# Three patch blocks taken from the setup into the first pair's steps, and the shifted kernel's round trip on GpSimd's queue

## The chip, the cores and the metric

The kernel runs on one core of one Trainium2 chip. The metric is the device time of one execution in microseconds. The kernel before was timed three times: 2675.13, 2679.13 and 2679.56 us, the median is 2679.13. All rows come from one profiled execution of 2677.02 us.

## The reference, cut to what matters

64 images of 3 x 224 x 224 are cut into 8 x 8 patches of 2352 values each. A matrix turns every patch into a token of 128 values, which gets a bias and is multiplied by its position's embedding. A class token goes ahead of the 64 patch tokens, and 128 text tokens (an embedding with a short convolution) behind them: 193 rows for each of the 64 sequences. Four layers follow, each added to its input: attention with distances between points, a mixture of 64 experts with capacity 256, a state-space layer, and a mixture of 8 experts.

```python
patches = X.reshape(B, C, N_PATCHES, PATCH, N_PATCHES, PATCH)
patches = patches.transpose(0, 2, 4, 1, 3, 5).reshape(B, N_PATCHES * N_PATCHES, IN_D)
tokens = jnp.einsum('bpi,hi->bph', patches, W) + b
tokens = jnp.concatenate([cls, tokens], axis=1)
return tokens * pos_embed[None, :, :]
...
def step_fn(state, u_t):
    new = jnp.einsum('nm,bhm->bhn', Ab, state) + u_t[..., None] * Bb
    return (new, jnp.einsum('n,bhn->bh', c, new).real)
_, ys = jax.lax.scan(step_fn, init, jnp.moveaxis(u, 1, 0))
```

The scan of the state-space layer is linear and the same for all sequences, so the kernel computes its response to one impulse, a row of 194 values, once, and applies it as a matrix whose diagonals are constant (a Toeplitz matrix).

## The kernel before, in words

Four phases run one after the other, each a block with one program per engine, with a barrier of all engines between them: `setup_phase`, `token_phase`, `expert_phase` and `layer_phase`.

**The setup** turns all patches into tokens and prepares constants. The 4096 patches are 16 blocks of 256. A block is 19 chunks of 128 values deep: 19 matmuls of 128 x 128 by 128 x 256 that add up in one of two banks (`patches(i)`, line 275; each matmul stands twice in the rows, as float32 is passed in two records). DVE adds the bias, multiplies by the positions and writes `m.tok` (`tokens(i)`, line 351). Blocks are loaded into two buffers in turn, 2.4 MB each: the first two by ScalarE's queue, the others by SP's (lines 233 to 235), each as soon as the block two before it is multiplied. Between the blocks, TensorE and DVE do small steps in an order written out by hand. The last of these form the state-space kernel: eight doublings (line 326), each one group of matmuls that needs DVE's copies of the group before, with blocks 10 to 14 put behind the doublings 0, 2, 4, 6 and 7 (`BLOCK_AFTER`, line 264). Then a matmul gives the kernel row (line 337), DVE copies it and adds one value (lines 515 to 517), and block 15 is multiplied.

The Toeplitz matrix needs the kernel row shifted by one column in each partition. This goes over DRAM, on ScalarE's queue (lines 254 to 260): zeros are stored ahead of a scratch row `kpad`, then the kernel row behind them; when both have landed, two loads read 97 overlapping rows of 194 values each, every row starting one value further on (`hank`). TensorE waits for both loads (line 339), reverses the rows with a permutation matmul (line 341), and DVE copies the result into `m.toep` (line 520). Earlier on the same queue stand the load of `wd` and eight 1 MB stores that zero the expert scratch.

**The token phase** works through 32 pairs of sequences. Ahead of its loop, the first pair's steps run alone: the output bias over all rows (line 954), text embedding (`embed`, 956), transposes of the pair's tokens into rows (`tokens`, 957), the layer norm's transposes (`normed`, 958), four projections, each followed by a matmul that adds squares (959 to 961), values (962) and the first row scores (965). Between these steps TensorE waits for ScalarE, DVE or GpSimd. GpSimd waits for the output bias before it copies the first pair's patch tokens from `m.tok` (lines 651 to 655). SP loads the text indices `ybuf` (line 639) after some 60 semaphore increments; DVE makes one-hot columns of them (line 1158). The result of each pair is kept in `m.hres`, 97 partitions by 32 pairs by 512 values, first written by GpSimd's `residual_in` (line 660), pair by pair.

Of the kernel before, what the change touches and what calls it, by code (L numbers as in the profile page):

```python
# [10 lines left out]
ALU = mybir.AluOpType  # L11
# [8 lines left out]
HID = 128  # L20
# [8 lines left out]
GROUPS, GB = 8, 8  # L29
VOCAB = 125  # L30
# [94 lines left out]
def memory(nc, ctx):  # L125
# [9 lines left out]
    m.hres = sb("hres", [ROWS, PAIRS, TILES, HID])  # L135
# [26 lines left out]
def setup_phase(nc, m, d, ctx):  # L162
# [3 lines left out]
    with ExitStack() as own:  # L166
# [9 lines left out]
        NT = GB * NPATCH // 2  # L176
        ps = [own.enter_context(nc.psum_tensor(f"setup_ps{n}", [128, 512], F32)) for n in range(4)]
        tps = [own.enter_context(nc.psum_tensor(f"tok_ps{n}", [128, NT], F32)) for n in range(2)]
        wtok = sb("wtok", [128, KCH, 128]); pat = [sb(f"patches{n}", [128, KCH, NT]) for n in range(2)]
# [18 lines left out]
        hk = sem("hankel_loaded"); zz = sem("zero_row_set"); own_step = sem("setup_dve_step")  # L198
# [31 lines left out]
        def _(sp):  # L230
            for dst, src in loads:
                sp.dma_start(dst, src, allow_slow_non_contiguous=True).then_inc(ld, 16)
            for i in range(2, 2 * GROUPS):
                sp.wait_ge(mm[i % 2], i // 2)
                sp.dma_start(pat[i % 2][:, :, :], d["xpat"][i]).then_inc(loaded[i % 2], 16)

        @block.gpsimd
        def _(pool):
            nc.gpsimd.memset(zrow[:, :], 0.0).then_inc(zz, 1)
        @block.scalar  # L240
        def _(act):
# [12 lines left out]
            act.dma_start(d["kpad"][0:1, 0:SEQ], zrow[0:1, 0:SEQ]).then_inc(kst, 16)  # L254
            act.wait_ge(kern_ready, 1)
            act.dma_start(d["kpad"][0:1, SEQ:SEQ + SEQP], krow[:, :]).then_inc(kst, 16)
            act.wait_ge(kst, 32)
            for a in range(2):
                src = bass.AP(tensor=d["kpad"].tensor, offset=ROWS * (1 - a), ap=[[1, ROWS], [1, SEQP]])
                act.dma_start(hank[:, a, :], src).then_inc(hk, 16)  # L260
# [3 lines left out]
        BLOCK_AFTER = {0: 10, 2: 11, 4: 12, 6: 13, 7: 14}  # L264
# [7 lines left out]
        def _(pe):  # L272
# [65 lines left out]
            patches(15)  # L338
            pe.wait_ge(hk, 32)
# [6 lines left out]
        def _(dve):  # L346
# [171 lines left out]
            tokens(15)  # L518
# [7 lines left out]
def token_phase(nc, m, d, ctx):  # L526


    with ExitStack() as own:
# [63 lines left out]
        pos_read, slot_ready, scattered = sem("pos_read"), sem("slot_ready"), [sem(f"scattered{n}") for n in range(2)]  # L593
        own_t, own_f, own_b, own_c = sem("dve_text"), sem("dve_front"), sem("dve_back"), sem("dve_routing")
# [112 lines left out]

        @block.tensor
        def _(pe):
            T = nc.tensor  # L710
            pe.wait_ge(preset, PRESET)
# [241 lines left out]

            T.matmul(pb[0:ROWS, 1, 0:HID], lhsT=ones[0:1, 0:ROWS], rhs=m.bo_row[:, :], start=True, stop=True
                     ).then_inc(bob_mm, 1)
            embed(1)
            tokens(1)
            normed(1)
            for k in range(4):
                project(1, k)  # L960
                add_squares(1, k)
# [1261 lines left out]
```

## Time and profile before

| what | us |
|---|---|
| runs of the kernel (median of 3) | 2679.13 (2675.13 to 2679.56) |
| the profiled execution | 2677.02 |
| its span, first to last instruction | 2675.1 |
| TensorE busy, share of the span | 2356.3, 88% |
| DVE, ScalarE, GpSimd busy | 1849.0, 1043.5, 1594.7 |

Span and profiled execution differ by 1.9 us. A time in a row is counted from the span's start. PE is TensorE's matmuls, DVE is VectorE, ACT is ScalarE, POOL is GpSimd, SP is the engine that only issues DMAs; a q behind a name means that engine's instruction queue, where DMAs are issued. Busy shares are averages over four phases with different limits; the setup and the first pair's steps are the first 229 us.

### The profile page before, as it was taken

The numbers are of one execution on the slowest core, as the hardware profiler recorded it, in microseconds if no ns is written. First come the engines' busy times: TensorE is split into PE (matmuls) and PEld (weight loads), VectorE is DVE, ScalarE is ACT, GpSimd is POOL, SyncE is SP. The second block draws the span as 40 slices with busy tenths as digits, with TensorE's granted clock in tenths as the row PEclk, the third lists the DMA queues.
The fourth block names the chain that finished last, engine by engine and source line by source line (L and its number), as shares of the span: only waits on it lengthen the run. The fifth ranks groups of instructions, "written<-read, shape, count | busy, mean of one in ns | idle before, by whom it ended". The sixth has DMA issues, their size and how long they took to land. (4 is left out here: it accounts for less than half of the span.)

```text
span 2675.1 us, 46263 instructions
## 1 busy us (share of the span) xinstructions
PE 2356.3 (88%) x15022; PEld 1487.8 (56%) x15022; DVE 1849.0 (69%) x5215; ACT 1043.5 (39%) x2180; POOL 1594.7 (60%) x1004
## 2 busy tenths in 40 slices
PE   7877999999898889896471799999999999999998
PEld 6764555555555555554251455555555555555565
DVE  1313677777777777776232788888888888888752
ACT  0004555556556556553130233333333333333332
POOL 0000166666666666667416877877777877778621
PEclk9986999999999999998685799999999999999999
DMA  7930011110000000000570222122221222212211
GB/s 278 361 152 6 5 20 18 18 18 16 15 13 14 11 10 9 9 5 6 154 231 16 64 67 60 48 63 65 66 66 43 63 65 65 66 43 63 62 55 33
DMA packets 175098, 163.27 MB, mean 61 GB/s; under 512 B 114486, under 2 KB 162439, under 8 KB 167482
## 3 DMA queue, kind: packets, MB, share of 16 engines
q1 hardware_dynamic: 49826, 115.06, 12.4%
q0 software_dynamic: 114688, 23.11, 6.1%
q10 hardware_dynamic: 10520, 24.27, 2.3%
q8 instruction: 38, 0.62, 0.1%
q14 instruction: 26, 0.21, 0.0%
HBM read 128.46 MB, written 36.28 MB: 62 GB/s over the span
## 5 line engine op out<-in xcount | busy, mean ns | idle before, releaser
L1701 POOL DMA_INDIRECT s_gathered<-scratch_y,s_slots x256 | 568.1, 2219 | 53.9 <-issue 50.2
L678 POOL DMA_INDIRECT scratch_buf<-xf,slot_i x256 | 553.9, 2164 | 75.8 <-issue 74.8
L1922 ACT ACTIVATE s_silu<-s_gate_ps 128x388 f32<-128x388 f32 x512 | 252.5, 493 | 621.8 <-PE s_gate_ps L1823 621.2
L1823 PE MATMUL s_gate_ps<-s_xgT,tok 128*128 128x388 f32 x1024 | 428.6, 500 | 0.5
L1828 PE MATMUL s_up_ps<-s_x_expert,tok 128*128 128x388 f32 x1024 | 418.0, 490 | 10.7 <-POOL s_x_expert L1710 10.7
L2091 DVE TENSOR_TENSOR s_hidden<-s_silu,s_up_ps 128x388 f32<-128x388 f32 x512 | 281.8, 555 | 206.8 <-PE s_up_ps L1828 188.2
L1836 PE MATMUL s_moe_ps<-s_hidden,wd 128*128 128x388 f32 x1024 | 418.8, 491 | 0.0
L1188 DVE TENSOR_REDUCE minus_maxima<-scores 97x4 f32<-97x772 f32 x256 | 246.8, 964 | 117.5 <-PE scores L765 103.7
L1710 POOL TENSOR_TENSOR s_x_expert<-s_xgT,s_w_all 128x388 f32<-128x388 f32 x256 | 260.5, 1019 | 80.6 <-PE s_up_ps L1828 52.7
L1828 PEld LDWEIGHTS s_up_ps<-s_x_expert,tok 128*128 128x128 f32 x1024 | 194.8, 190 | 150.8 <-POOL s_x_expert L1710 11.9
L776 PE MATMUL scores<-q,k 32*97 32x194 f32 x2048 | 234.7, 346 | 47.9 <-DVE q L1197 36.4
L1836 PEld LDWEIGHTS s_moe_ps<-s_hidden,wd 128*128 128x128 f32 x1024 | 192.4, 190 | 147.3 <-DVE s_hidden L2091 15.3
L1043 ACT ACTIVATE probs<-scores 97x776 f32<-97x776 f32 x256 | 207.7, 811 | 130.0 <-PE scores L776 130.0
L1823 PEld LDWEIGHTS s_gate_ps<-s_xgT,tok 128*128 128x128 f32 x1024 | 178.3, 191 | 108.8 <-DVE s_hidden L2091 17.9
L765 PE MATMUL scores<-k,q 32*97 32x193 f32 x2048 | 234.6, 347 | 0.0
L776 PEld LDWEIGHTS scores<-q,k 32*97 32x97 f32 x2048 | 152.0, 160 | 133.1 <-issue 78.5
L281 PE MATMUL tok_ps<-patches,wtok 128*128 128x256 f32 x608 | 142.9, 397 | 24.0 <-DMA patches<-in_xpat 23.9
L765 PEld LDWEIGHTS scores<-k,q 32*97 32x97 f32 x2048 | 149.8, 161 | 0.3 <-issue 0.3
L1714 POOL TENSOR_TENSOR s_rstd<-s_var,s_nhalf 97x8 f32<-97x8 f32 x32 | 53.6, 1675 | 159.0 <-DVE s_var L1995 159.0
L662 POOL TENSOR_TENSOR hres<-h_sb,bo_all 97x512 f32 (+1 forms) x32 | 40.8, 1274 | 175.3 <-ACT h_sb L1003 175.3
L281 PEld LDWEIGHTS tok_ps<-patches,wtok 128*128 128x128 f32 x608 | 120.3, 200 | 42.7 <-issue 14.5
L672 POOL TENSOR_TENSOR rstd<-var_eps,nhalf 97x4 f32<-97x4 f32 x32 | 33.4, 1044 | 157.4 <-DVE var_eps L1219 157.4
(332 smaller groups left out, 4019.2 us busy)
## 6 DMA issues: line engine op xcount, KB each, us to landing
s_w_all<-scratch_buf SPq DMA_DIRECT2D x32, 1552.0 KB, 6.3
patches<-in_xpat SPq DMA_DIRECT2D x14, 2432.0 KB, 9.4
scratch_buf<-zrow ACTq DMA_DIRECT2D x8, 1024.0 KB, 33.2
x_rows<-scratch_buf SPq DMA_DIRECT2D x16, 512.0 KB, 5.1
scratch_y<-x_out ACTq DMA_DIRECT2D x16, 512.0 KB, 6.7
patches<-in_xpat ACTq DMA_DIRECT2D x2, 2432.0 KB, 16.1
scratch_buf<-xf,slot_i POOLq DMA_INDIRECT x256, 5.2
x_w<-in_w SPq DMA_DIRECT2D x16, 256.0 KB, 6.1
```

Of the source, the lines that this page charges most:

```text
L281: last = T.matmul(tps[n][:, :], lhsT=wtok[:, k, :], rhs=pat[n][:, k, :], start=(k == 0), stop=(k == KCH - 1))
L678: nc.gpsimd.indirect_dma_start(out=d["buf1"], out_offset=bass.IndirectOffsetOnAxis(ap=sli[:, n:n + 1], axis=0), in_=xf[:, n % TILES, :], i ...
L765: last = T.matmul(at[0:ROWS, hh, SEQ * qt:SEQ * qt + SEQ], lhsT=q_[rows, g, c:c + ROWS], rhs=k_[rows, g, HALF * b:HALF * b + SEQ], start=T ...
L776: last = T.matmul(at[0:ROWS, hh, HALF * kt:HALF * kt + HALF], lhsT=k_[rows, g, c:c + ROWS], rhs=q_[rows, g, HALF * b:HALF * b + HALF], sta ...
L1188: V.tensor_reduce(mp[:, e, :, 64 * e + MAXROW:64 * e + 64:32].rearrange("p t h -> p h t"), sview, AX_X, ALU.min).then_inc(m_ready, 1)
L1701: nc.gpsimd.indirect_dma_start(out=ga2[p][:, n, :], out_offset=None, in_=d["y1"], in_offset=bass.IndirectOffsetOnAxis(ap=sl2[p][:, n:n + 1 ...
L1710: nc.gpsimd.tensor_tensor(xe[e % NX][:, :], xgT[p][:, :], wB[p][:, e, :], ALU.mult).then_inc(xe_ready, 1)
L1823: T.matmul(g_ps[c][:, 0:COLS], lhsT=m.tok[:, at:at + 128], rhs=xgT[p][:, :], start=True, stop=True).then_inc(gate_mm, 1)
L1828: T.matmul(u_ps[c][:, 0:COLS], lhsT=m.tok[:, at:at + 128], rhs=xe[e % NX][:, :], start=True, stop=True).then_inc(up_mm, 1)
L1836: x = T.matmul(y_ps[:, 0:COLS], lhsT=m.wd[:, e, c, :], rhs=hh[k % 4][:, :], start=(k == 0), stop=(k == CHUNKS - 1))
L1922: A.activation(sg[k % 2][:, :], g_ps[k % 2][:, 0:COLS], ACT.Silu).then_inc(sg_ready, 1)
L2091: V.tensor_tensor(hh[k % 4][:, :], sg[k % 2][:, :], u_ps[k % 2][:, 0:COLS], ALU.mult).then_inc(h_ready, 1)
```

## The change

- Blocks 13, 14 and 15 are no longer multiplied in the setup. SP still loads 13 and 14 there, as soon as blocks 11 and 12 are multiplied, with semaphores of their own that live on. Block 15 is issued by ScalarE in the token phase when block 13 is multiplied.
- `BLOCK_AFTER` keeps three blocks: 10, 11 and 12 behind the doublings 0, 3 and 6.
- The patch weights and both patch buffers must outlive the setup. They are laid over the pairs from 9 on of `m.hres`, which grows to 128 partitions.
- In the token phase TensorE does block 13 first, ahead of its wait for the preset buffers; 6 chunks of block 14 behind the embedding and 13 behind the transposes of the tokens; two chunks of block 15 ahead of each of the four projections and two ahead of each squares matmul, and 3 ahead of the values. They add up in banks that the first pair does not use yet; DVE turns them into tokens between the second one-hot and the first maxima, and TensorE waits for that before the pairs start.
- The store of zeros, the store of the kernel row and the two loads of the shifted kernel are issued by GpSimd instead of ScalarE, the zeros at the start; each of the two loads has a semaphore of its own.

```diff
+BLOCK = GB * NPATCH // 2
+LATE = (13, 14, 15)
...
-    m.hres = sb("hres", [ROWS, PAIRS, TILES, HID])
+    kept = sb("hres", [128, PAIRS, TILES, HID])
+    m.hres = kept[0:ROWS, :, :, :]
+    late = kept[:, 8:, :, :].rearrange("p a j c -> p (a j c)")
...
+    m.late_loaded = [ctx.enter_context(nc.semaphore(f"late_patches_loaded{i}")) for i in LATE]
...
-            for i in range(2, 2 * GROUPS):
+            for i in range(2, LATE[2]):
                 sp.wait_ge(mm[i % 2], i // 2)
-                sp.dma_start(pat[i % 2][:, :, :], d["xpat"][i]).then_inc(loaded[i % 2], 16)
+                arrived = m.late_loaded[i - LATE[0]] if i in LATE else loaded[i % 2]
+                sp.dma_start(pat[i % 2], d["xpat"][i]).then_inc(arrived, 16)
 
         @block.gpsimd
         def _(pool):
             nc.gpsimd.memset(zrow[:, :], 0.0).then_inc(zz, 1)
+            pool.wait_ge(zz, 1)
+            pool.dma_start(d["kpad"][0:1, 0:SEQ], zrow[0:1, 0:SEQ]).then_inc(kz, 16)
+            pool.wait_ge(kz, 16)
+            pool.wait_ge(kern_ready, 1)
+            pool.dma_start(d["kpad"][0:1, SEQ:SEQ + SEQP], krow[:, :]).then_inc(kst, 16)
+            pool.wait_ge(kst, 16)
+            for a in range(2):
+                src = bass.AP(tensor=d["kpad"].tensor, offset=ROWS * (1 - a), ap=[[1, ROWS], [1, SEQP]])
+                pool.dma_start(hank[:, a, :], src).then_inc(hk[a], 16)
...
-        BLOCK_AFTER = {0: 10, 2: 11, 4: 12, 6: 13, 7: 14}
+        BLOCK_AFTER = {0: 10, 3: 11, 6: 12}
...
-            patches(15)
-            pe.wait_ge(hk, 32)
+            for a in range(2):
+                pe.wait_ge(hk[a], 16)
...
+        late_ps = (at[:, 2, 0:BLOCK], at[:, 3, 0:BLOCK], xb[:, 0:BLOCK])
...
-            pe.wait_ge(preset, PRESET)
+
+            def late_patches(n, chunks):
+                if chunks[0] == 0:
+                    pe.wait_ge(m.late_loaded[n], 16)
+                for k in chunks:
+                    last = T.matmul(late_ps[n], lhsT=m.wtok[:, k, :], rhs=m.pat[LATE[n] % 2][:, k, :],
+                                    start=(k == 0), stop=(k == KCH - 1), skip_group_check=True)
+                if chunks[-1] == KCH - 1:
+                    last.then_inc(late_mm, 1)
...
+            late_patches(0, range(KCH))
+            pe.wait_ge(preset, PRESET)
             T.matmul(pb[0:ROWS, 1, 0:HID], lhsT=ones[0:1, 0:ROWS], rhs=m.bo_row[:, :], start=True, stop=True
                      ).then_inc(bob_mm, 1)
             embed(1)
+            late_patches(1, range(0, 6))
             tokens(1)
+            late_patches(1, range(6, KCH))
             normed(1)
             for k in range(4):
+                late_patches(2, range(4 * k, 4 * k + 2))
                 project(1, k)
+                late_patches(2, range(4 * k + 2, 4 * k + 4))
                 add_squares(1, k)
+            late_patches(2, range(16, KCH))
             values(1)
...
             maxima_turned(1, 0)
+            pe.wait_ge(late_ready, len(LATE))
             passes(pe, body)
...
+            act.wait_ge(late_mm, 1)
+            act.dma_start(m.pat[LATE[2] % 2], d["xpat"][LATE[2]]).then_inc(m.late_loaded[2], 16)
             act.wait_ge(bob_mm, 1)
...
             one_hot(2)
+            late_tokens(0)
+            late_tokens(1)
+            late_tokens(2)
             maxima(1, 0)
```

## Rows read from the trace of the kernel before

**Rows 1.** Timeline of all engines, 157 to 206: start, duration, engine, line, operation.

```profile
173.81 0.15 DVE L517 TENSOR_TENSOR krow<-krow,dsc 1x1 f32<-1x1 f32 x1
173.99 0.22 ACTq L256 DMA_DIRECT2D scratch_kpad<-krow  x1
175.09 0.94 ACTq L260 DMA_DIRECT2D hank<-scratch_kpad  x2
...
186.27 0.32 POOL L643 MEMSET onehot<- 125x258 f32 x1 [183.71 <-POOLq L523]
...
190.44 11.81 SPq L639 DMA_DIRECT2D ybuf<-in_ytxt  x3
```

**Rows 2.** Timeline of TensorE in the setup's last third, idle before in brackets.

```profile
123.97 8.37 PE L281 MATMUL tok_ps<-patches,wtok 128*128 128x256 f32 x38
132.17 0.28 PE L328 MATMUL setup_ps<-vm,qw 128*128 128x2 f32 x2
...
133.91 0.39 PE L328 MATMUL setup_ps<-vm,qw 128*128 128x4 f32 x2 [0.90 <-DVE vm L511]
...
164.34 0.33 PE L328 MATMUL setup_ps<-vm,qw 128*128 128x66 f32 x2
...
172.86 0.49 PE L337 MATMUL setup_ps<-vm,bc 128*1 128x194 f32 x2
173.60 8.47 PE L281 MATMUL tok_ps<-patches,wtok 128*128 128x256 f32 x38 [0.25 <-DMA patches<-in_xpat]
183.64 0.90 PE L341 MATMUL setup_ps<-hank,cst 97*97 97x194 f32 x4 [1.57 <-DMA hank<-scratch_kpad]
```

**Rows 3.** Windows: length, busy us of PE, PEld, DVE, ACT, POOL; clock, DMA share, GB/s.

```profile
184.00:229.00 45.00, 22.74 (x52) 10.17 (x50) 6.12 (x21) 9.42 (x18) 5.19 (x10) 0.53 0.03 9
```

**Rows 4.** Timeline of TensorE in the first pair's steps.

```profile
194.07 1.23 PE L718 MATMUL work<-onehot,embt 125*128 125x258 f32 x2 [4.60 <-DVE onehot L1158]
...
203.25 0.91 PE L733 MATMUL work<-cst,xh 97*128 97x97 f32 x4 [5.35 <-ACT xh L1012]
204.74 1.66 PE L743 MATMUL work<-xT,wq 128*128 128x388 f32 x2 [0.58 <-ACT xT L1017]
...
229.00 0.64 PE L776 MATMUL scores<-q,k 32*97 32x194 f32 x2 [1.18 <-DVE q L1197]
```

**Rows 5.** DMA issues: count, KB each, median us to landing.

```profile
patches<-in_xpat SPq DMA_DIRECT2D x14, 2432.0 KB, 9.4
...
scratch_buf<-xf,slot_i POOLq DMA_INDIRECT x256, 5.2
...
s_gathered<-scratch_y,s_slots POOLq DMA_INDIRECT x256, 6.3
ybuf<-in_ytxt SPq DMA_DIRECT2D x32, 125.0 KB
...
hank<-scratch_kpad ACTq DMA_DIRECT2D x2, 73.5 KB
```

**Rows 6.** The page's costliest groups: busy us, mean ns of one, idle before.

```profile
L678 POOL DMA_INDIRECT scratch_buf<-xf,slot_i x256 | 553.9, 2164 | 75.8 <-issue 74.8
```

**Rows 7.** Windows of 5 us, for the granted clock (third number from the end).

```profile
180.00:185.00 5.00, 2.97 (x14) 2.06 (x12) 0.91 (x2) 0.00 (x0) 0.00 (x0) 1.00 0.04 14
185.00:190.00 5.00, 0.74 (x2) 0.40 (x2) 0.63 (x2) 0.28 (x1) 2.36 (x7) 0.64 0.01 2
...
270.00:275.00 5.00, 4.65 (x36) 2.24 (x32) 1.27 (x2) 2.01 (x4) 0.00 (x0) 0.50 0.00 0
```

**Rows 8.** Timeline of TensorE, early blocks behind small matmuls and behind a wait.

```profile
37.56 11.18 PE L281 MATMUL tok_ps<-patches,wtok 128*128 128x256 f32 x38
...
70.57 10.05 PE L281 MATMUL tok_ps<-patches,wtok 128*128 128x256 f32 x38 [4.11 <-DMA patches<-in_xpat]
```

**Rows 9.** Timeline of TensorE in pair 1's loop, a projection.

```profile
251.37 0.92 PE L743 MATMUL work<-xT,wq 128*128 128x388 f32 x2
```

**Rows 10.** The patch blocks' tile, its DMAs.

```profile
DMA to landing us min/median/max: 8.5/9.4/19.0
```

More of the change, by code:

```diff
@@ L134, in memory @@
     m.tok = sb("tok", [128, max(BATCH * NPATCH, E2 * 2 * EH2)])
-    m.hres = sb("hres", [ROWS, PAIRS, TILES, HID])
+    kept = sb("hres", [128, PAIRS, TILES, HID])
+    m.hres = kept[0:ROWS, :, :, :]
+    late = kept[:, 8:, :, :].rearrange("p a j c -> p (a j c)")
+    m.wtok = late[:, 0:KCH * 128].rearrange("p (k c) -> p k c", k=KCH)
+    m.pat = [late[:, KCH * (128 + BLOCK * n):KCH * (128 + BLOCK * (n + 1))].rearrange("p (k t) -> p k t", k=KCH)
+             for n in range(2)]
+    m.late_loaded = [ctx.enter_context(nc.semaphore(f"late_patches_loaded{i}")) for i in LATE]
     m.slots1 = sb("slots1", [ROWS, PAIRS, 2 * TILES], I32)
@@ L174, in sem @@
             return sems[-1]
-        NT = GB * NPATCH // 2
+        NT = BLOCK
         ps = [own.enter_context(nc.psum_tensor(f"setup_ps{n}", [128, 512], F32)) for n in range(4)]
         tps = [own.enter_context(nc.psum_tensor(f"tok_ps{n}", [128, NT], F32)) for n in range(2)]
-        wtok = sb("wtok", [128, KCH, 128]); pat = [sb(f"patches{n}", [128, KCH, NT]) for n in range(2)]
+        wtok, pat = m.wtok, m.pat
         emb = sb("emb", [VOCAB, 128]); cw = sb("cw", [128, 2])
@@ L197, in setup_phase @@
         ld = sem("setup_loaded"); zs = sem("scratch_zeroed"); kst = sem("kernel_stored")
-        hk = sem("hankel_loaded"); zz = sem("zero_row_set"); own_step = sem("setup_dve_step")
+        hk = [sem(f"hankel_loaded{a}") for a in range(2)]; kz = sem("kernel_pad_zeroed"); zz = sem("zero_row_set"); own_step = sem("setup_dve_step")
         exp_done = sem("step_size_ready")
@@ L253, in _ @@
             act.dma_start(d["y1"][SLOTS1:SLOTS1 + 128, :], zrow[:, 0:128]).then_inc(zs, 16)
[L254 to L260, printed above, removed]
             act.wait_ge(zs, 16 * (SLOTS1 // 2048 + 1))
             act.wait_ge(wdl, 16)
-        BLOCK_AFTER = {0: 10, 2: 11, 4: 12, 6: 13, 7: 14}
+        BLOCK_AFTER = {0: 10, 3: 11, 6: 12}
         doublings = []
@@ L517, in _ @@
             step(V.tensor_tensor(krow[:, 0:1], krow[:, 0:1], dsc[:, :], ALU.add), kern_ready, 1)
-            tokens(15)
             dve.wait_ge(toep_mm, 1)
@@ L593, in token_phase @@
         pos_read, slot_ready, scattered = sem("pos_read"), sem("slot_ready"), [sem(f"scattered{n}") for n in range(2)]
+        late_mm, late_ready = sem("late_patches_mm"), sem("late_tokens_ready")
         own_t, own_f, own_b, own_c = sem("dve_text"), sem("dve_front"), sem("dve_back"), sem("dve_routing")
@@ L1152, in variance, with late_tokens @@
                 step(ins)
+            def late_tokens(n):
+                dve.wait_ge(late_mm, n + 1)
+                V.scalar_tensor_tensor(
+                    out=m.tok[:, BLOCK * LATE[n]:BLOCK * LATE[n] + BLOCK].rearrange("p (b t) -> p b t", b=GB // 2),
+                    in0=late_ps[n].rearrange("p (b t) -> p b t", b=GB // 2), scalar=m.tokb[:, 0:1],
+                    in1=m.posT[:, None, 1:1 + NPATCH].broadcast_to([128, GB // 2, NPATCH]),
+                    op0=ALU.add, op1=ALU.mult).then_inc(late_ready, 1)
             def one_hot(f):
```

## The prediction

> **What bounds the kernel now.** I read the windows by stage first, then the timeline of the setup's last third, then the one of the first pair's steps, then the DMA issues and the clock. The four phases follow each other behind barriers: GpSimd's first instruction of the token phase starts at 186.27 us, released by the barrier of line 523 [rows 1]. What is cut ahead of that barrier therefore comes off the end one for one, as long as the later phases find nothing new to wait for.
>
> In the setup's last third TensorE is the bound: a patch block takes 8.20 us from start to start (123.97 to 132.17) and the steps of the state-space power sit between blocks [rows 2]. The last value of the kernel row is ready at 173.96 (173.81 + 0.15) [rows 1]; then comes the round trip over DRAM, and its matmul starts at 183.64, after 1.57 us of idle that ended with a DMA [rows 2]. So the round trip takes 9.65 us counted from its issue at 173.99 [rows 1], and block 15 (8.47 us from 173.60 [rows 2]) lies beside it.
>
> The first pair's steps are the opposite: from 184 to 229 TensorE is busy 22.74 of 45 us at a mean granted clock of 0.53 [rows 3]. It waits 4.60 us for the text indices, 5.35 us for the normed rows, and 0.58 us for ScalarE in each small step [rows 4]. The scores of pair 1 start at 229.00 [rows 4], 42.7 us after the barrier.
>
> **The change part by part.**
>
> *Blocks 13 and 14 leave the chain to the kernel row.* Between blocks 10 and 15 the steps are a matmul group, then DVE's copies. Block 13 takes 8.2 us with it. Block 14 stands between the last doubling (164.34) and the kernel's matmul (172.86), 8.52 us [rows 2]; in its place stands 0.33 us of that matmul and a wait for DVE's copy, taken as 0.90 us, the same wait as ahead of the uncovered doubling at 133.91 [rows 2]: 7.3 us saved. With three blocks among eight doublings instead of five, one more such wait of 0.90 us is uncovered. Kernel row ready: 8.2 + 7.3 - 0.9 = 14.6 us earlier, near 159.4.
>
> *The round trip moves to GpSimd's queue and loses its cover.* Block 15 is no longer beside it, so TensorE idles for all of it. No direct DMA of GpSimd is in the trace, so I bound it. Below: the store on ScalarE's queue freed the next issue after 1.1 us (173.99 to 175.09), and the 125-row load of the text indices was used 3.6 us after its issue (190.44 to 194.07) [rows 1, 4]: 4.7 us. Above: GpSimd's indirect transfers of 97 rows take 2.16 us of the engine each and up to 6.3 us to land [rows 5, 6], so 6.3 for the store, 2 x 2.2 for two issues one behind the other, 6.3 for the last to land: 17.0 us. The nearest row is the same transfers from ScalarE, 9.65 us; I take 10.5, because block 14's load (issued near 157, 9.4 us [rows 5]) now runs beside the first half of it. Cost 0.85 us. GpSimd has nothing else in the setup; behind its new waits stand only the two loads, and only TensorE waits for these. Its early zero store hides behind the first loads.
>
> The two loads of the shifted kernel, 73.5 KB each in 97 rows, took up to 8.5 us (175.09 to 183.64), where the 125 KB of text indices took at most 3.6 [rows 1, 4, 5]: rows by count, not bytes, set this price. The Trainium skill, "DMA: Bandwidth & Descriptors", section "Why a DMA increments its semaphore by 16 and not by 1", says that a transfer is dealt to the largest number of engines up to 16 that divides its outer size, which makes one engine for 97 rows, and that GpSimd's direct copies are sometimes spread over all 16 instead. The row agrees with the first half; by the second the sum would be some 5 us better (first rival).
>
> *Idle lowers the clock.* TensorE had nothing from the end of the Toeplitz matmuls (184.54) to the barrier [rows 1, 2], and its granted clock went from 1.00 (180 to 185) to 0.64 (185 to 190) and was 0.53 over 184 to 229, so nearly all of that at the 1.2 GHz level [rows 3, 7]. An idle of over 10 us will do the same, so the four Toeplitz matmuls (0.90 us [rows 2]) cost some 0.4 us more, and block 13 starts at half clock. A block after a wait of 4.11 us took 10.05 us, 1.7 more than the 8.37 of block 10 [rows 2, 8]; one behind a row of tiny matmuls 11.18 [rows 8]. I charge 1.7, up to 2.8. The skill's "TensorE: Matmul & The Clock Gate", Part 1, says that the slow state is the default and that activity releases it: it speaks against a bare wait ahead of the blocks, and the rows agree.
>
> *Three blocks in the first pair's steps.* They come as 19, 6 + 13, and 2 + 2 chunks around each projection, 3 at the end. A chunk is 8.37 / 19 = 0.44 us, so the 13 (5.7 us) cover the wait of 5.35 and the pairs (0.88) cover 0.58; the first 19 cover the wait for text indices [rows 2, 4]. So TensorE is the bound throughout and dense enough to keep its clock: three blocks 25.1, ramp 1.7, its own work of 22.74 us [rows 3] at the full clock. A projection takes 1.66 us low and 0.92 full [rows 4, 9], so 22.74 x 0.554 = 12.6. Add 1.2 us for the last wait for DVE's maxima, which no chunk covers (1.18 [rows 4]): 40.6 us against 42.7. Gain 2.1 us.
>
> Block 15 is loaded by ScalarE when block 13 is done, 10.1 us after the barrier (8.37 + 1.7), and needed after block 14 and four small pieces of TensorE's own work. Two of these take 1.23 and 0.91 us low [rows 4]; four of that size make 4.3 us, at the full clock 2.4: needed at 10.1 + 8.4 + 2.4 = 20.9. Landing takes 9.4 us in the median (8.5 to 19.0 [rows 10]), so it is there with 1.4 us to spare. That issue stands ahead of the output bias on ScalarE, and GpSimd's first patch copy waits for this bias; both are done by 12 us, ahead of the first transposes near 14.
>
> *At nothing:* SP's shorter loop (blocks 13 and 14 stay on it, nothing queues behind); ScalarE's queue without the round trip; the three token instructions on DVE, which sit between the second one-hot and the maxima, where the last waits for block 15 but the row scores come later still; TensorE's wait for them, behind the maxima; the patch buffers laid over rows of the residual store that pair 9 writes first.
>
> *After that.* The pairs start at the full clock instead of at half. Pair 2 shows what follows: the clock fell again in its fourth step (0.50 from 270 to 275 [rows 7]) though it had begun full. I take 0, between 3 us worse and 4 us better.
>
> **Sum:** 14.6 - 0.85 - 0.4 + 2.1 = 15.4 us off the profiled execution's 2677.0: 2661.6. The median shown is 2.1 us above that execution, so 2663.7, rounded to 2664.
>
> **The rivals.**
>
> *GpSimd's loads are spread.* If its two loads run on many engines, the round trip nears its lower bound, 5.5 us: 5 us better, 2659. For it: the loads are few bytes [rows 5]. Against: no row of GpSimd lands in under 5.2 us in the median [rows 5]. Chance 0.15.
>
> *The uncovered round trip is long.* At 17.0 us it takes back 6.5 more: 2670. Against it: those rows are indirect transfers, each with an address for every row [rows 5, 6]. Chance 0.10.
>
> *Block 15 comes late.* If it takes 19.0 us as the slowest did [rows 10], TensorE stands 10.1 + 19.0 - 20.9 = 8.2 us ahead of the first projection: 2672. Against: in the setup's last third, with the zero fills over, TensorE waited 0.25 us for a block at the most [rows 2]. Chance 0.06.
>
> *The late blocks run at the low clock.* Place: from the barrier to the first pair's scores. If the gaps left between pieces keep the clock at 1.2 GHz, as 0.53 over this stretch shows now [rows 3], the 57 chunks cost twice 0.44 us, 50.2, and the old work its 22.74: 74 us instead of 40.6, so 33.5 us worse: 2697. It decides once the low stretch costs over 15.4 us, that is if about half the chunks run low. Against: after waits of 4 us the clock came back within one block [rows 8]. Chance 0.06 for slower; 0.06 for a mix that cancels the gain (also the case in which the moved blocks lengthen the first pair as much as they shorten the setup).
>
> **How the numbers follow.** Forecast 0.57, spread 0.15, long 0.10, late block 0.06: all faster by over 5.4 us (0.2%, about what a measurement of this kernel can tell from no change), together 0.88. Same 0.06, slower 0.06. The range takes in the spread loads with a full clock in the pairs (2659 - 4, and 1 for the run) and the late block: 2654 to 2673.
>
> **What would show it.** In the new trace: the kernel's matmul near 158; no TensorE work but the Toeplitz matmuls from there to the barrier, and these near 170; GpSimd's first token instruction near 173; block 13 in about 10 us behind it; granted clock 1.00 from then to the first pair's scores, some 40 us after the barrier; projections at 0.92. The prediction is wrong if the Toeplitz matmuls start after 176, if a wait for block 15 stands ahead of the first projection, or if the clock reads 0.50 in the middle of the late blocks.

## The result, and the profile after

The changed kernel takes **2651.57 us** in the median (2646.47 to 2654.96), the kernel before 2677.32 beside it: a ratio of 0.9905 with a 95% interval of 0.989 to 0.9919, 25.7 us faster. The forecast was 2664 with a range of 2654 to 2673: the sign was right, the size was not, and the result lies below the range. The profiled executions' spans are 2675.1 before and 2648.5 after.

| landmark, us | before | after | difference | as predicted |
|---|---|---|---|---|
| kernel row ready | 173.96 | 160.22 | -13.7 | -14.6 |
| Toeplitz matmuls start | 183.64 | 170.85 | -12.8 | -13.75 |
| GpSimd's first token instruction | 186.27 | 174.25 | -12.0 | -13.35 |
| first scores of pair 1 | 229.00 | 213.43 | -15.6 | -15.4 |
| layer phase, first instruction | 1388.98 | 1374.51 | -14.5 | -15.4 |
| span | 2675.1 | 2648.5 | -26.6 | -15.4 |

So up to the layer phase the sum came out nearly as forecast, in part by luck: at the barrier 1.3 us less had come off than forecast, in the first pair's steps 1.4 more. Then 12.1 us more came off in a phase whose code the change does not touch.

The timeline of all engines from blocks 11 and 12, the last of the setup, to the barrier, to be read against [rows 1, 2] (idle before an instruction and what ended it in brackets):

```profile
136.24 9.42 PE L292 MATMUL tok_ps<-hres 128*128 128x256 f32 x38
...
149.95 8.37 PE L292 MATMUL tok_ps<-hres 128*128 128x256 f32 x38
...
159.10 0.49 PE L348 MATMUL setup_ps<-vm,bc 128*1 128x194 f32 x2 [0.61 <-DVE vm L522]
...
160.07 0.15 DVE L528 TENSOR_TENSOR krow<-krow,dsc 1x1 f32<-1x1 f32 x1
160.80 0.56 POOL L253 DMA_DIRECT2D scratch_kpad<-krow  x1 [157.17 <-DVE krow L528]
166.70 1.12 POOL L257 DMA_DIRECT2D hank<-scratch_kpad  x2 [5.34 <-DMA scratch_kpad<-krow]
...
170.85 1.58 PE L352 MATMUL setup_ps<-hank,cst 97*97 97x194 f32 x4 [11.26 <-DMA hank<-scratch_kpad]
...
174.25 0.31 POOL L654 MEMSET onehot<- 125x258 f32 x1 [6.43 <-POOLq L533]
```

The round trip takes 10.05 us from the store's issue to the Toeplitz matmul, 5.9 of them for the store (160.80 to 166.70) and 4.15 for the loads. Before, the store freed the loads' issue after 1.1 us and the loads took 8.5 [rows 1, 2].

TensorE's timeline in the first pair's steps, against [rows 4, 9]:

```profile
185.53 0.70 PE L739 MATMUL work<-onehot,embt 125*128 125x258 f32 x2
186.07 2.75 PE L729 MATMUL scores<-hres 128*128 128x256 f32 x12
188.66 0.60 PE L747 MATMUL work<-cst,hT 128*97 128x128 f32 x4
189.09 5.78 PE L729 MATMUL scores<-hres 128*128 128x256 f32 x26
194.71 0.50 PE L754 MATMUL work<-cst,xh 97*128 97x97 f32 x4
195.04 1.05 PE L729 MATMUL heads_out<-hres 128*128 128x256 f32 x4
195.94 0.81 PE L764 MATMUL work<-xT,wq 128*128 128x388 f32 x2
```

No bracket is left in these rows: the chunks of blocks 14 and 15 stand where TensorE waited 4.60, 5.35 and 0.58 us, and a projection takes 0.81 to 0.92 us where it took 1.66. The windows, as in [rows 3, 7] (length, busy us of PE, PEld, DVE, ACT, POOL, then the granted clock, the DMA share and GB/s):

```profile
160.00:165.00 5.00, 0.00 (x0) 0.00 (x0) 0.19 (x2) 0.00 (x0) 0.56 (x1) 0.73 0.89 378
165.00:170.00 5.00, 0.00 (x0) 0.00 (x0) 0.00 (x0) 0.00 (x0) 1.12 (x2) 0.50 0.47 91
...
175.00:180.00 5.00, 5.00 (x15) 4.02 (x14) 0.00 (x0) 0.00 (x0) 1.59 (x5) 0.57 0.05 17
180.00:185.00 5.00, 5.00 (x25) 4.24 (x23) 0.36 (x1) 0.00 (x0) 0.00 (x0) 1.00 0.12 39
...
210.00:215.00 5.00, 3.67 (x32) 2.22 (x30) 2.27 (x5) 1.07 (x2) 0.00 (x0) 0.85 0.01 5
215.00:220.00 5.00, 4.51 (x27) 2.61 (x24) 3.21 (x9) 2.23 (x3) 1.26 (x1) 0.50 0.07 22
```

The clock falls to 1.2 GHz while TensorE idles in the round trip, is back at 2.4 GHz in block 13, and falls again as pair 1's loop begins.

**The layer phase.** It runs 26 pairs in a loop. In each pair GpSimd fetches eight times 97 rows with an indirect DMA (a gather, `s_gathered`), and VectorE normalises rows with four operations (`s_xn`). Before, the first of these took 36.03 us and the other 25 took 36.91 to 36.96. After, they take 36.87 and 36.02 in turn, 13 of each: 26 x 36.94 less 13 x (36.87 + 36.02) is 12.9, less the 0.9 of that first pair 12.0 us. Two neighbours in windows of a pair's length:

```profile
1915.17:1951.19 36.02, 36.02 (x131) 21.90 (x130) 29.27 (x83) 12.69 (x30) 28.61 (x21) 1.00 0.22 62
1951.19:1988.05 36.86, 36.61 (x131) 21.70 (x130) 31.18 (x83) 12.47 (x30) 28.71 (x20) 1.00 0.23 61
```

In the short one TensorE is busy for all of it; in the long one VectorE needs 1.9 us more for the same 83 instructions. GpSimd's timeline at the start of the two pairs, and VectorE's:

```profile
1915.17 0.18 POOL L1737 COPY s_slots<-slots 97x8 int32 x1
1915.82 1.00 POOL L1752 TENSOR_TENSOR s_x_expert<-s_xgT,s_w_all 128x388 f32<-128x388 f32 x1 [0.47 <-POOL s_slots L1737]
1917.02 2.25 POOL L1743 DMA_INDIRECT s_gathered<-scratch_y,s_slots  x1 [0.20 <-issue]
...
1951.19 0.18 POOL L1737 COPY s_slots<-slots 97x8 int32 x1
1951.75 1.01 POOL L1752 TENSOR_TENSOR s_x_expert<-s_xgT,s_w_all 128x388 f32<-128x388 f32 x1 [0.38 <-POOL s_slots L1737]
1952.95 2.26 POOL L1743 DMA_INDIRECT s_gathered<-scratch_y,s_slots  x1 [0.19 <-issue]
```

```profile
1916.96 2.40 DVE L2047 TENSOR_SCALAR s_xn<-s_h,s_meanvar,s_rstd 97x128 f32<-97x128 f32 x4
1919.29 0.54 DVE L2133 TENSOR_TENSOR s_hidden<-s_silu,s_up_ps 128x388 f32<-128x388 f32 x1
...
1952.97 3.38 DVE L2047 TENSOR_SCALAR s_xn<-s_h,s_meanvar,s_rstd 97x128 f32<-97x128 f32 x4
1956.27 0.54 DVE L2133 TENSOR_TENSOR s_hidden<-s_silu,s_up_ps 128x388 f32<-128x388 f32 x1
```

In the short pair VectorE's `s_xn` starts at 1916.96 and GpSimd's first gather at 1917.02, 0.06 us behind; the four operations take 2.40 us. In the long pair the gather starts at 1952.95, 0.02 us ahead; the same four take 3.38, and the hidden state that TensorE needs stands behind them. Later operations of the same pair then meet other gathers too. The four, short pair first, with the shortest, the median and the longest in ns:

```profile
L2047 DVE TENSOR_SCALAR s_xn<-s_h,s_meanvar,s_rstd x4: 340/641/1827, 1917.0 to 1918.4; 97x128 f32<-97x128 f32 x4
L2047 DVE TENSOR_SCALAR s_xn<-s_h,s_meanvar,s_rstd x4: 341/1054/1997, 1953.0 to 1955.2; 97x128 f32<-97x128 f32 x4
```

In the short pair two of them get through at 0.34 us each, and the third takes 1.83 and ends 0.02 us behind the gather; the fourth ends 0.07 us later. In the long pair only one gets through; the second takes 2.00 and ends 0.02 us behind the gather, and the fourth, which is now one place later, lies beside GpSimd's next operation (`s_x_expert`, 1.02 us) and takes 1.14. The Trainium skill, "SBUF — State Buffer", section "Who interferes with whom", has the rule: VectorE's two-port operations and GpSimd share one pair of ports, the one that issues first keeps it for the whole instruction and the other blocks; "Issue order, not op shape, decides who blocks." These rows agree: 0.08 us of order cost 0.98 us in `s_xn`, and the operation that is held ends just behind the gather.

To start first is not quite enough. GpSimd's and VectorE's rows of a long pair of the kernel before:

```profile
1714.15 2.27 POOL L1701 DMA_INDIRECT s_gathered<-scratch_y,s_slots  x1 [0.20 <-issue]
```

```profile
1714.14 3.42 DVE L2005 TENSOR_SCALAR s_xn<-s_h,s_meanvar,s_rstd 97x128 f32<-97x128 f32 x4
```

Here `s_xn` leads by 0.01 us and takes 3.42 all the same. Over these 26 pairs in all 18 programs traced for this document (468 pairs), each with a lead of 0.015 us or less is long (36.8 to 37.0 us), each with a lead of 0.018 or more is short (36.0 to 36.3), and in between both occur. Below, a pair is won where `s_xn` leads by enough, and lost where it does not.

### The profile page after: what moved, and what is told of

Its sections match the earlier page's. It is cut to its first block and busy times, and to the rows that moved or that the text cites. A ratio compares the mean times of both kernels' runs of the same rounds, so it can differ in the third digit from the quotient of the medians.

```text
span 2648.5 us, 46262 instructions
## 1 busy us (share of the span) xinstructions
PE 2345.8 (89%) x15022; PEld 1491.0 (56%) x15022; DVE 1822.0 (69%) x5215; ACT 1045.4 (39%) x2180; POOL 1591.5 (60%) x1008
## 5 line engine op out<-in xcount | busy, mean ns | idle before, releaser
L1743 POOL DMA_INDIRECT s_gathered<-scratch_y,s_slots x256 | 563.0, 2199 | 53.7 <-issue 50.0
L673 POOL TENSOR_TENSOR hres<-h_sb,bo_all 97x512 f32 (+1 forms) x32 | 40.6, 1268 | 165.4 <-ACT h_sb L1032 165.4
L292 PE MATMUL tok_ps<-hres 128*128 128x256 f32 x494 | 118.5, 403 | 22.9 <-DMA hres<-in_xpat 22.9
L292 PEld LDWEIGHTS tok_ps<-hres 128*128 128x128 f32 x494 | 99.5, 204 | 38.6 <-issue 14.5
```

The costliest lines, as they stand in the source:

```text
L292: last = T.matmul(tps[n][:, :], lhsT=wtok[:, k, :], rhs=pat[n][:, k, :], start=(k == 0), stop=(k == KCH - 1))
L1743: nc.gpsimd.indirect_dma_start(out=ga2[p][:, n, :], out_offset=None, in_=d["y1"], in_offset=bass.IndirectOffsetOnAxis(ap=sl2[p][:, n:n + 1 ...
```

## The experiments

Two questions: where the layer phase's 12 us came from, and what the steps of the setup were worth. The theory is a race: which of `s_xn` and the first gather is ahead decides each pair's length. The first rival is the queue: GpSimd's four new transfers shorten its gathers (2219 ns in the mean before, 2199 after). The second: the late blocks leave something behind. Pair lengths below are those of the loop of the layer phase.

**The round trip alone** (t1_trip), blocks as before:

```diff
+            pool.dma_start(d["kpad"][0:1, SEQ:SEQ + SEQP], krow[:, :]).then_inc(kst, 16)
+            pool.wait_ge(kst, 16)
+                pool.dma_start(hank[:, a, :], src).then_inc(hk[a], 16)
-            act.dma_start(d["kpad"][0:1, SEQ:SEQ + SEQP], krow[:, :]).then_inc(kst, 16)
-                act.dma_start(hank[:, a, :], src).then_inc(hk, 16)
```

> The kernel before with the round trip of the shifted kernel alone put on GpSimd's queue (with the zero store and the split of the wait as in the change); all sixteen blocks stay in the setup. Block 15's 8.5 us on TensorE (172.9 to 182.1) still cover the trip, so the setup gains at most the 1.6 us by which the Toeplitz matmul (183.64) now waits past them. Theory of the race (in each pair of the layer phase the four s_xn operations of VectorE take 2.4 us where they start before GpSimd's first gather and 3.4 us where they start after it; which of them is first hangs on less than 0.1 us): the layer phase may come out either way, in steps of about 12 us, and its pairs take 36.0 or 36.9 us each. Theory of the queue (the four more transfers that GpSimd issues shift its ring of descriptors, and gathers run faster for it): the layer phase must be shorter by 12 us, so 2663 to 2666 in all. Theory that the late blocks leave something behind for it: layer phase as before, 2675 to 2678 in all.

Measured: 2662.77 us, ratio 0.9951 (0.9935 to 0.9967). The setup gained 1.56 us (first token instruction at 184.71); pairs settle at 36.02 and 36.87 in turn. Block 15 hides the trip; its store was landed after 1.83 us:

```profile
174.79 0.56 POOL L244 DMA_DIRECT2D scratch_kpad<-krow  x1 [171.16 <-DVE krow L520]
176.62 1.12 POOL L248 DMA_DIRECT2D hank<-scratch_kpad  x2 [1.27 <-DMA scratch_kpad<-krow]
```

The layer phase's gain comes without any late block: the second rival falls.

**The late blocks alone** (t2_late): the change, with the trip's lines back on ScalarE's queue as before.

> The change with the round trip put back on ScalarE's queue, as in the kernel before; the late blocks stay late. The kernel's row is ready near 160.2 as in the change, the trip takes 9.65 us as before or some more beside block 14's load (in the change 10.05 from the store's issue), so the token phase starts within 1 us of the change's. Theory of the queue: the layer phase goes back to 36.9 us for every pair, 12 us more than the change, 2662 to 2665. Theory that the late blocks leave something behind: as the change, 2650 to 2653. Theory of the race: either.

Measured: 2669.8 us, ratio 0.997 (0.9959 to 0.9981). Pairs: three at 36.0 to 36.2, then 36.92 to the end; gathers take 2.27 us as before. I had expected the setup within 1 us of the change's; its first token instruction came at 182.75, 8.5 us later than in the change. TensorE's and ScalarE's rows:

```profile
152.60 10.76 PE L290 MATMUL tok_ps<-hres 128*128 128x256 f32 x38
...
164.14 0.49 PE L346 MATMUL setup_ps<-vm,bc 128*1 128x194 f32 x2 [0.61 <-DVE vm L519]
179.35 1.61 PE L349 MATMUL setup_ps<-hank,cst 97*97 97x194 f32 x4 [14.71 <-DMA hank<-scratch_kpad]
```

```profile
165.30 0.22 ACTq L265 DMA_DIRECT2D scratch_kpad<-krow  x1
170.51 1.39 ACTq L269 DMA_DIRECT2D hank<-scratch_kpad  x2
```

The trip took 14.05 us here, 4.0 more than in the change, and the row was 5.0 us later, since this execution began its doublings 2.0 later and ran block 12 at a lower clock (10.76 us where the change had 8.37).

**Empty instructions ahead of the gather** (n1_before_nudge, on the kernel before, n2_after_nudge on the change):

```diff
                     if there(r + 2):
+                        if e == 0:
+                            for _ in range(4):
+                                pool.nop(nofuse=True)
                         gather(p, e)
```

> The kernel before with four empty instructions on GpSimd ahead of the first gather of each pair of the layer phase and nothing else, so that this gather starts some 0.1 us later. Theory of the race: s_xn starts first in every pair, its four operations take 2.4 us in place of 3.4, pairs take 36.0 us in place of 36.9, and over some 26 pairs the kernel is faster by about 24 us, 2650 to 2656. Theories of the queue and of the late blocks: no faster, 2676 to 2682 (26 pairs by up to 0.2 us of empty instructions, if they lie on the path).

> The changed kernel with the same four empty instructions on GpSimd ahead of the first gather of each pair. Theory of the race: the every-second pair that still takes 36.9 us goes to 36.0 us too, 13 of them, 12 us: 2637 to 2642. The other theories: 2650 to 2656.

Measured: 2677.97 (1.0002, 0.9992 to 1.0012) and 2652.14 (0.9912, 0.9895 to 0.9928): no gain on either kernel. But the gather did not move either (1.77 us into the pair in the first, as before), so this tells nothing for or against the race.

**A real operation ahead of the gather** (n3_before_pause, n4_after_pause), zeros into a tile that nobody reads:

```diff
                     if there(r + 2):
+                        if e == 0:
+                            nc.gpsimd.memset(pause[:, :], 0.0)
                         gather(p, e)
```

> The kernel before with one small operation on GpSimd (zeros into 97x8 numbers that nobody reads; a row of such a memset takes 0.10 us) ahead of the first gather of each pair of the layer phase, and nothing else; the four empty instructions had not moved that gather at all. The gather then starts at about 1.9 us of a pair, after s_xn's 1.78. Theory of the race: s_xn's four operations take 2.4 us in place of 3.4 in every pair, the loop's pairs take 36.0 us in place of 36.93, and some 25 pairs make the kernel faster by about 23 us, 2651 to 2658. If the length of the pair comes from anything else: as before or later by up to 0.2 us a pair, 2676 to 2683.

> The changed kernel with the same small operation. Theory of the race: each second pair goes from 36.87 to 36.0 us too, 13 of them, 11 to 12 us: 2638 to 2643, faster than both kernels. If the length of the pair comes from anything else: 2650 to 2656.

Measured: 2654.09 (0.9912, 0.9889 to 0.9936) and 2642.91 (0.987, 0.9852 to 0.9888). One operation of 0.11 us a pair makes the kernel before 22 us faster; all pairs of its loop take 36.0 to 36.14. GpSimd's and VectorE's rows of one of them:

```profile
1924.45 1.01 POOL L1711 TENSOR_TENSOR s_x_expert<-s_xgT,s_w_all 128x388 f32<-128x388 f32 x1 [0.46 <-POOL s_slots L1696]
1925.39 0.11 POOL L1730 MEMSET s_pause<- 97x8 f32 x1
1925.69 2.27 POOL L1702 DMA_INDIRECT s_gathered<-scratch_y,s_slots  x1 [0.19 <-issue]
```

```profile
1925.59 2.46 DVE L2008 TENSOR_SCALAR s_xn<-s_h,s_meanvar,s_rstd 97x128 f32<-97x128 f32 x4
```

`s_xn` is first by 0.10 us and takes 2.46 us. The gather is as long as ever (2.27), so its length is not what makes the pair short: the race is shown, and the queue is no direct cause. In the changed kernel three of 26 pairs still take 36.91. In each of the three `s_xn` leads by only 0.017 us; the rows of one:

```profile
1587.79 2.25 POOL L1744 DMA_INDIRECT s_gathered<-scratch_y,s_slots  x1 [0.19 <-issue]
```

```profile
1587.77 3.42 DVE L2050 TENSOR_SCALAR s_xn<-s_h,s_meanvar,s_rstd 97x128 f32<-97x128 f32 x4
```

**Why this change won every second race.** The first gather of a pair takes 2.25 or 2.26 us in nearly every pair where GpSimd issued a transfer of its own in the setup, and 2.27 where it did not, so a smaller dose was given to the kernel before: only the early store of zeros, in one transfer (m1_zero_store) or in four parts (m4_zero_stores).

```diff
+            for a, b in [(0, 48), (48, 96), (96, 144), (144, 193)]:
+                pool.dma_start(d["kpad"][0:1, a:b], zrow[0:1, a:b]).then_inc(kz, 16)
-            act.dma_start(d["kpad"][0:1, 0:SEQ], zrow[0:1, 0:SEQ]).then_inc(kst, 16)
```

> The kernel before with the store of zeros into the shifted kernel's scratch (one row, one transfer, early in the setup) moved from ScalarE's queue to GpSimd's; the rest of the round trip stays on ScalarE's. The setup keeps its time. Theory of the queue (any transfer that GpSimd issues itself ahead of the gathers shortens them from 2.27 to 2.25 us and lets each second pair win the race): 36.0 and 36.87 in turn, 2663 to 2667. If four transfers or their 196 rows are needed, or it is chance: pairs of 36.93, 2675 to 2680.

> The same, with the zeros stored in four transfers of 48 or 49 numbers, so as many transfers as GpSimd issues for the round trip in the change, but with four rows in place of 196. Theory that the number of transfers decides: gathers of 2.25 us, pairs of 36.0 and 36.87 in turn, 2663 to 2667. Theory that the rows (the descriptors that GpSimd has written) decide, or chance: gathers of 2.27, pairs of 36.93, 2675 to 2680.

Measured: 2676.32 (0.9995, 0.9985 to 1.0005) and 2664.87 (0.996, 0.9945 to 0.9975). Gathers took 2.25 us in both; pairs took 36.87 throughout in the first; in the second, after six at 36.0 to 36.15, they took 36.9 and 36.02 in turn. The shorter gather alone does not win. The first entered its loop with a lost race, the second with won ones. The outcome of the first race does not settle it, though: the changed kernel's own loop began with a lost pair (gather at 1.76 us into the pair, `s_xn` at 1.88, as in m1_zero_store) and won the next. To see what the way in does, it was forced: four more pairs written out ahead of the loop, with `s_xn` held back in those four (x4_after_late, on the change), or with two small GpSimd operations there (x2_before_four, x3_store_four, on the kernel before and on m1_zero_store).

```diff
-            for r in range(first, 4):
+            for r in range(first, 8):
...
-            with eng.Fori(1, (PAIRS - 6) // 2 + 1) as i:
+            with eng.Fori(3, (PAIRS - 6) // 2 + 1) as i:
...
+                if isinstance(f, int) and 5 <= f <= 8:
+                    V.tensor_scalar(pause[:, 0, :], rs[:, 0, :], 1.0, None, ALU.add)
+                    V.tensor_scalar(pause[:, 1, :], rs[:, 1, :], 1.0, None, ALU.add)
```

> The changed kernel with four more pairs written out ahead of the loop, and in these four two small VectorE operations ahead of s_xn, so that s_xn starts after the gather and the race is lost up to the loop; the loop is as in the change. Theory that with gathers of 2.25 us both ways last, and the way in decides: all pairs of the loop at 36.87, 2661 to 2665, some 11 us of the change's gain gone with nothing of the setup touched. Theory that gathers of 2.25 us bring the alternation back by themselves: 36.0 and 36.87 in turn, 2651 to 2656.

Measured: 2659.82 (0.9936, 0.9921 to 0.9951), all pairs of the loop at 36.86 to 36.91: 7 to 8 us of the change's gain are gone with its setup and the code of its loop untouched, and the traced layer phase is 11.5 us longer (1285.5 for 1274.0), so the way in can take them. In the written-out pairs the gather starts at 1.61 us, not 1.76, so they might have been lost without the two operations too; which of the two edits did it is not told apart. Its rows of a pair of the loop:

```profile
1916.28 2.25 POOL L1744 DMA_INDIRECT s_gathered<-scratch_y,s_slots  x1 [0.20 <-issue]
```

```profile
1916.29 3.39 DVE L2051 TENSOR_SCALAR s_xn<-s_h,s_meanvar,s_rstd 97x128 f32<-97x128 f32 x4
```

> The kernel before with four more pairs of the layer phase written out ahead of its loop, and the two small GpSimd operations ahead of the first gather in the written-out pairs only; the loop itself is as before, so the race is won up to there by force and is free after. In the runs so far gathers took 2.27 us and the free loop soon lost every race where GpSimd had issued no transfer of its own in the setup (three kernels), and 2.25 us and won every second race where it had (seven kernels of eight). Theory that the gather's 0.02 us decides which alternation lasts: within some pairs of the loop the pairs take 36.93 us again, 2670 to 2676. Theory that only the way into the loop decides: the loop goes on at 36.0, or 36.0 and 36.9 in turn, 2652 to 2666.

> The same with the store of zeros moved to GpSimd's queue (the run with that alone had gathers of 2.25 us, entered its loop losing the race, and lost it in all pairs). Theory that the gather's length decides which alternation lasts once the loop is entered fast: 36.0 and 36.87 in turn to the end, 2660 to 2666. Theory that only the way in decides: the same pattern as in the run beside it without the store. Theory that it is chance: all pairs at 36.87, 2673 to 2677.

Measured: 2679.07 (1.0002, 0.9993 to 1.0012) and 2675.65 (0.999, 0.998 to 0.9999). In the written-out pairs (all four in the first, the last two in the second, whose first two were won) the gather starts at 1.67 to 1.69 us and `s_xn` at 1.83, so the two operations were too few. Both loops were entered with lost races and stayed at 36.9 (in the first, one pair of 36.04 fell back at once). They do not answer what they were made for.

**Block 14's load held back** (c1_hold), and with two small operations ahead of the gather (c2_hold_pause):

```diff
                 sp.wait_ge(mm[i % 2], i // 2)
+                if i == LATE[1]:
+                    for a in range(2):
+                        sp.wait_ge(hk[a], 16)
                 arrived = m.late_loaded[i - LATE[0]] if i in LATE else loaded[i % 2]
```

> The changed kernel with the load of block 14 held on SyncE's queue until the shifted kernel's two loads have landed, so that nothing bulky is in flight during the round trip. In the change the store of the row took 5.9 us from its issue (160.80) to the issue of the loads (166.70), while block 14's load ran; with all blocks in the setup and GpSimd's round trip alone it took 1.83 us (174.79 to 176.62). Theory that the store waits behind block 14's packets: 2 us in place of 5.9, the trip 6 to 6.5 us in place of 10.05, GpSimd's first operation of the token phase 4 us sooner after the kernel's row, block 14 still lands (some 10 us from about 167) ahead of its first matmul near 183: 2646 to 2650 with the layer phase's pairs as in the change, some 11 us more or less if these fall otherwise. Theory that the trip is slow whatever runs beside it: 2650 to 2654 by the same count.

> The same with two small GpSimd operations (4 columns of zeros each) ahead of the first gather of each pair of the layer phase; with one, the changed kernel still lost 3 of some 26 races, with s_xn at 1.78 and the gather at 1.80. Theory of the race: the gather starts at 1.85 or later in every pair, all of the loop's pairs take 36.0 us: 2.6 us less than with one operation, and 4 us less from the round trip: 2635 to 2639.

Measured: 2651.66 (0.9898, 0.9882 to 0.9915) and 2636.25 (0.985, 0.9833 to 0.9866). The trip fell to 6.08 us, the store to 1.91:

```profile
164.50 0.56 POOL L256 DMA_DIRECT2D scratch_kpad<-krow  x1 [160.87 <-DVE krow L531]
166.41 1.12 POOL L260 DMA_DIRECT2D hank<-scratch_kpad  x2 [1.36 <-DMA scratch_kpad<-krow]
```

So the store had waited beside block 14's load; in the change the one landed at 166.41 and the other at 166.87, and ScalarE's store beside the same load took 5.2 us too (t2_late, 165.30 to 170.51). The first run's total does not show it, and its forecast missed. Its profiled execution was the slowest of its four (2656.47): block 11 took 10.75 and block 12 10.05 us at a lower clock, the store was issued 3.7 us later than in the change, and from GpSimd's last residual write to the layer phase it took 206.5 us where the change took 201.1 (before 200.7, t1_trip 205.9, t2_late 205.0). The cause of that spread is open. The second run has the gain, and all its pairs take 36.0 us.

**Another order of blocks among the doublings** (c3_order):

```diff
-        BLOCK_AFTER = {0: 10, 3: 11, 6: 12}
+        BLOCK_AFTER = {0: 10, 2: 11, 4: 12}
```

> The changed kernel with the three blocks that stay among the doublings put after the first, third and fifth doubling in place of the first, fourth and seventh. In the change two doublings in a row without a block let the granted clock fall, and block 11 took 9.42 us in place of 8.37. Theory that the gaps' number in a row matters: block 11 and 12 take 8.4 us each, but the last three doublings run in a row at a lower clock, their matmuls longer by up to 1 us in all; the kernel's row comes between 1.0 us sooner and 1.0 us later, 2649 to 2655 with pairs as in the change. Theory that only their sum counts: the same time to 0.5 us.

Measured: 2646.69 (0.9887, 0.9871 to 0.9904), below what either theory gave. Blocks 11 and 12 took 8.37 us each, the row's store was issued at 159.28 (160.80 in the change), and, what I had not counted, block 14's load was by then further along, so that store took 3.5 us, not 5.9. GpSimd's first token instruction came at 170.35.

**The loads on ScalarE's queue** (c4_loads_act), the store on GpSimd's:

```diff
-            pool.wait_ge(kst, 16)
-                pool.dma_start(hank[:, a, :], src).then_inc(hk[a], 16)
+            act.wait_ge(kst, 16)
+                act.dma_start(hank[:, a, :], src).then_inc(hk[a], 16)
```

> The changed kernel with the two loads of the round trip issued on ScalarE's queue, its store still on GpSimd's. In the change GpSimd's loads brought the Toeplitz matmul 4.15 us after their issue; on ScalarE's queue it came 8.55 us after it in the kernel before (175.09 to 183.64) and 8.84 with the late blocks alone (170.51 to 179.35). Theory that the queue sets the time of these loads (97 rows of 776 bytes each at offsets of 4 bytes): token phase 4.4 us later, 2654 to 2658 with pairs as in the change. Theory that what else is in flight sets it: 2650 to 2654.

Measured: 2656.32 (0.992, 0.9904 to 0.9937). The loads were issued at 170.59 and the Toeplitz matmul started at 179.25: 8.66 us, against 4.15 from GpSimd's queue. The queue sets the time of these loads. The trace's DMA packets show how: from ScalarE's queue they were 194 packets of 776 bytes, one behind the other from 171.51 to 178.62; from GpSimd's, in the change, 28 packets of 4656 bytes (six rows) and 26 of 776, up to 15 at once, from 167.98 to 170.37.

**All that helped, together** (x1_all): the order of c3_order, the hold, the two small operations.

> The changed kernel with the three edits that helped, together: the blocks after the first, third and fifth doubling, block 14's load held until the shifted kernel's loads have landed, and two small GpSimd operations ahead of the first gather of each pair of the layer phase. From the run with the last two (2636.25): the row's store at 159.3 in place of 161.0, all else equal, 2633 to 2636. If the order's gain lay only in block 14's load being issued sooner (which the hold takes away): 2636 to 2638.

Measured: **2632.81 us** (2629.54 to 2634.35), ratio 0.9828 (0.9815 to 0.9842): 45.7 us faster than the kernel before and 18.8 faster than the change. First token instruction at 168.21; all but one of the loop's pairs at 36.0.

## Why the prediction was wrong

- **The step that failed** is "What is cut ahead of that barrier therefore comes off the end one for one, as long as the later phases find nothing new to wait for", and its term "After that": "I take 0, between 3 us worse and 4 us better". I looked only at what pair 1 and 2 would do with the clock, and took the layer phase as fixed because its code is. It holds a race that is decided by some 0.02 us of lead and is worth 0.9 us a pair. The change won it in every second of 26 pairs: 12 us, the whole of the miss (the profiled spans differ by 26.6 where the sum said 15.4). Won races need no late block (t1_trip) and can be had with no change of the setup (n3_before_pause); the way into the loop can take them away again (x4_after_late). What the change did to the way in is not settled: gathers are 0.01 to 0.02 us shorter wherever GpSimd issued transfers of its own, and no program with 2.27 us gathers kept its won races unaided, but m1_zero_store shows that 2.25 us are not enough. Of the programs whose layer phase got no new work, the seven in which GpSimd issued two or more transfers of its own all came to win every second pair (the change, n2_after_nudge, t1_trip, c1_hold, c3_order, c4_loads_act, m4_zero_stores), and the four with one or none all came to lose every pair (the kernel before, n1_before_nudge, t2_late, m1_zero_store). That is a pattern, not a cause.
- **Kernel row.** Predicted -14.6, measured -13.7, of which 1.0 was there ahead of the first doubling (123.30 before, 122.34 after): -12.8 for the blocks. The term was mis-sized because I counted the uncovered waits but not the clock. Behind two doublings in a row without a block (granted clock 0.87 from 131.21 to 136.24) the second took 1.39 us from its start to the block's, where an uncovered one had taken 0.77, and block 11 took 9.42 us in place of 8.37 (clock 0.89). With single gaps ahead of the blocks (c3_order, whose last three doublings have no block behind them) it took 8.37, and the row came 35.99 us after the first doubling where the kernel before took 50.65: 14.7 less, as the term said. In the eight executions traced with the change's order, blocks 11 and 12 together took 0.9 to 4.1 us more than twice 8.37; in the two with the order of c3_order, none.
- **Round trip.** Predicted 10.5 from the issue, measured 10.05: right in sum by luck, wrong in its parts. The store took 5.9 us, not 1.1, as block 14's load ran beside it (0.85 was charged for that); the loads took 4.15, not 8.5. That "rows by count, not bytes, set this price" holds for ScalarE's queue alone: the same 194 rows cost half of it from GpSimd's. The rival "GpSimd's loads are spread" (0.15) had the loads right. The Trainium skill, "DMA: Bandwidth & Descriptors", section "Why a DMA increments its semaphore by 16 and not by 1", says that GpSimd's direct copies are sometimes spread over all 16 engines; 4.15 against 8.66 us agrees with that, and so do up to 15 packets at once, though no row here tells which engines carried them. Alone, the trip takes 6.08 us (c1_hold), 1.4 above the lower bound of 4.7.
- **Toeplitz matmuls at the low clock.** 1.58 us for 0.90: 0.7, not 0.4.
- **First pair's steps.** 39.2 us (174.25 to 213.43) against 40.6 predicted and 42.7 before; TensorE was busy 37.80 of them at a mean clock of 0.94. Block 13 took 10.92 us, nearer the upper bound for the ramp (2.8 over 8.37) than the 1.7 charged; block 15 was there in time.
- **Given back.** By the fifth pair 1.7 of the first pair's 3.5 us were gone (GpSimd's fifth residual write 139.8 us after its first token instruction, 141.5 before), with the clock at 0.50 from 215 to 220. This lies within the 3 us allowed, but two executions do not settle it: over all runs that write came after 137.8 to 142.0 us with the first pair's steps as before, and after 134.1 to 140.0 with the late blocks among them.

## What to carry to other kernels

A stage whose code is unchanged is not a stage whose time is unchanged: where VectorE and GpSimd run side by side in a loop, look for two operations that start within 0.1 us of each other and whose order changes the time of one (here `s_xn`, by 0.98 us), and on purpose put behind the one whose delay costs less. Before a small transfer on the critical path, see which bulk load is in flight, and hold that load if it is not needed yet. Where blocks fill the gaps of a chain of small matmuls, spread them so that no two gaps stand in a row ahead of a block.

## What the hardware showed that was not expected

- One GpSimd operation of 0.11 us ahead of a gather takes 0.9 us off a pair; four empty instructions there take and give nothing.
- The race is decided at a lead of 0.016 to 0.017 us of `s_xn`, not at zero: in 468 pairs no smaller lead won and no larger one lost. What the loser pays is one operation more that is left behind the gather and meets GpSimd's next one.
- A loop with such a race settles into a pattern and keeps it: all pairs at 36.94, all at 36.87, 36.02 and 36.87 in turn, or all at 36.0. What picks the pattern is open.
- A store of one row of 776 bytes took 1.9 us alone and 5.9 beside a bulk load (DMA share 0.89).
- Two loads of 97 rows took 4.15 us from GpSimd's queue, as 54 packets that overlap, and 8.66 from ScalarE's, as 194 one behind the other.
